# Attention over node tiles: the last products of a head pair carried into the next pair, keys projected ahead of queries, projections read bank by bank

## The edit

- Keys are projected first, into slot 0, and queries after them, into slot 1. Each has its own buffer, `kf` and `qf`.
- A projection signals each of its three banks, and ScalarE reads each bank as it is done. VectorE splits the first head's queries in two pieces, of 832 and 418 columns; the second head's at step 4 of the pair.
- The finals of a pair's last two groups, and their scalings, move into the next pair: behind its first two scores and into step 2 on TensorE, into steps 1 and 3 on VectorE. The last pair keeps them. The ring of row sums grows from 8 to 10 slots.
- The first pair is written out ahead of the loop. The small tile `stats` is placed elsewhere in SBUF.

```diff
-    SLOTS = 8
+    SLOTS = 10
...
-        qf = kf = sb("qkf", [128, N])
+        qf, kf = sb("qf", [128, N]), sb("kf", [128, N])
...
+            pair(0, False)
+            with e.Fori(1, MP - 1) as m:
                 pair(m, False)
             pair(MP - 1, True)
...
@@ TensorE @@
-                def linear(high, low, slot, free=None):
+                def linear(high, low, slot, done, free=None):
                     for b in range(3):
                         if free is not None:
                             e.wait_ge(at_v, free + b + 1)
@@ -1859,7 +1865,7 @@
                             for w, x in ((high, g.nTh), (high, g.nTl), (low, g.nTh)):
                                 ins = e.matmul(S[:, slot, b, 0:CW], w[:, k], x[:, k, cols], start=(k == 0 and w is high and x is g.nTh),
                                                stop=(k == KT - 1 and w is low))
-                    return ins
+                        ins.then_inc(done, 1)
...
                 def pair(m, last):
-                    e.wait_ge(qs_ok, 4 * m + 4)
                     e.wait_ge(k0v_ok, 3 * m + 3)
                     e.wait_ge(k0a_ok, m + 1)
+                    e.wait_ge(qs_ok, 6 * m + 4)
                     scores(0)
                     scores(1)
+                    if not opening(m):
+                        finals(m - 1, NT - 2)
                     for u in range(STEPS):
 
                         for b in range(3):
@@ -1911,48 +1919,59 @@
                             ins.then_inc(tt_mm, 1)
                         if u >= 2:
                             values(m, u // 2 - 1, u % 2)
+                        if u == 2 and not opening(m):
+                            finals(m - 1, NT - 1)
                         if u >= 4 and u % 2 == 0:
...
                         if u + 2 == NT:
                             e.wait_ge(k1_ok, 4 * m + 4)
+                            e.wait_ge(qs_ok, 6 * m + 6)
                         if u + 2 < STEPS:
                             scores(u + 2, free)
                         elif not last:
 
-                            high, low, done, c = ((wqh, wql, q_mm, 2), (wkh, wkl, k_mm, 4))[u + 2 - STEPS]
+                            high, low, done, c = ((wkh, wkl, k_mm, 4), (wqh, wql, q_mm, 2))[u + 2 - STEPS]
                             e.wait_ge(ws_ok, 4 * (m + 1) + c)
-                            linear(high, low, u % 2, free).then_inc(done, 1)
+                            linear(high, low, u % 2, done, free)
                     for part in range(2):
                         values(m, NT - 1, part)
-                    for gr in (NT - 2, NT - 1):
-                        finals(m, gr)
+                    if last:
+                        for gr in (NT - 2, NT - 1):
+                            finals(m, gr)
 
                 e.wait_ge(tw_ok, 2)
                 e.wait_ge(pad_ok, 4)
                 e.wait_ge(ws_ok, 4)
-                linear(wqh, wql, 0).then_inc(q_mm, 1)
-                linear(wkh, wkl, 1).then_inc(k_mm, 1)
+                linear(wkh, wkl, 0, k_mm)
+                linear(wqh, wql, 1, q_mm)
                 over_pairs(e, pair)
...
@@ ScalarE @@
+                def bank(out, slot, b, **kw):
+
+                    n = CW if b == 2 else CS
+                    return e.activation(out[:, b * CS:b * CS + n], S[:, slot, b, 0:n], ACT.Identity, **kw)
...
                 def queries(m):
 
-                    e.wait_ge(q_mm, m + 1)
-                    e.wait_ge(k1_ok, 4 * m)
-                    e.wait_ge(k0v_ok, 3 * m)
-                    wide(qf, 0, slice(0, 128), ACT.Identity, bias=qb[:, bass.ds(m, 1)], scale=DH ** -0.5).then_inc(qf_ok, 1)
+                    if not opening(m):
+                        e.wait_ge(qs_ok, 6 * m)
+                    for b in range(3):
+                        e.wait_ge(q_mm, 3 * m + b + 1)
+                        e.sem_inc(bank_started, 1)
+                        bank(qf, 1, b, bias=qb[:, bass.ds(m, 1)], scale=DH ** -0.5).then_inc(qf_ok, 1)
 
                 def keys(m):
-                    e.wait_ge(k_mm, m + 1)
-                    e.wait_ge(qs_ok, 4 * m + 4)
-                    wide(kf, 1, slice(0, 128), ACT.Identity, bias=kb[:, bass.ds(m, 1)]).then_inc(kf_ok, 1)
+                    if not opening(m):
+                        e.wait_ge(k1_ok, 4 * m)
+                        e.wait_ge(k0v_ok, 3 * m)
+                    for b in range(3):
+                        e.wait_ge(k_mm, 3 * m + b + 1)
+                        e.sem_inc(bank_started, 1)
+                        ins = bank(kf, 0, b, bias=kb[:, bass.ds(m, 1)])
+                    ins.then_inc(kf_ok, 1)
                     e.wait_ge(kf_ok, m + 1)
                     e.activation(kh[halves[1], 0], kf[halves[0]], ACT.Copy).then_inc(k0a_ok, 1)
 
@@ -1974,29 +1993,36 @@
                                 e.activation(A[:, s % 2, b * CS:b * CS + n], S[0:T, s % 2, b, 0:n], ACT.Exp,
                                              bias=nmax[:, s % 2:s % 2 + 1], accum_out=part[:, s % SLOTS, b:b + 1]).then_inc(exp_ok, 1)
                         if s == STEPS - 1 and not last:
-                            queries(m + 1)
+                            keys(m + 1)
                     if not last:
-                        keys(m + 1)
+                        queries(m + 1)
 
 
...
+                keys(0)
                 queries(0)
-                keys(0)
...
@@ VectorE @@
+                EDGE = 2 * CS
+
+                def split(m, h, cols, done):
+
+                    e.tensor_copy(qq[halves[h], h, cols], qf[halves[h], cols]).then_inc(qs_ok, 1)
+                    e.wait_ge(qs_ok, 6 * m + done)
+                    e.tensor_tensor(qq[halves[1 - h], h, cols], qf[halves[h], cols], qq[halves[h], h, cols].bitcast(F32),
+                                    ALU.subtract).then_inc(qs_ok, 1)
+
                 def queries(m):
 
-                    e.wait_ge(qf_ok, m + 1)
-                    for h in range(2):
-                        e.tensor_copy(qq[halves[h], h], qf[halves[h]]).then_inc(qs_ok, 1)
-                    e.wait_ge(qs_ok, 4 * m + 2)
-                    for h in range(2):
-                        e.tensor_tensor(qq[halves[1 - h], h], qf[halves[h]], qq[halves[h], h].bitcast(F32), ALU.subtract).then_inc(qs_ok, 1)
+                    e.wait_ge(qf_ok, 3 * m + 2)
+                    split(m, 0, slice(0, EDGE), 1)
+                    e.wait_ge(qf_ok, 3 * m + 3)
+                    split(m, 0, slice(EDGE, N), 3)
...
+                def heads(m, gr):
+
+                    e.wait_ge(f_mm, m * NT + gr + 1)
+                    for c in range(2):
+                        u = 2 * gr + c
+                        e.wait_ge(rc_ok, m * STEPS + u + 1)
+                        e.tensor_scalar(g.ao[:, u % NT, bass.ds(m * 128 + u // NT * DH, DH)], O[0:T, 1, c * DH:(c + 1) * DH],
+                                        rc[:, u % SLOTS:u % SLOTS + 1], None, ALU.mult).then_inc(ao_ok, 1)
+
                 def pair(m, last):
-                    for s in range(STEPS + 4):
+                    for s in range(STEPS + 4 if last else STEPS + 3):
...
                         if s == STEPS and not last:
+                            keys(m + 1)
+                        if s == STEPS + 1 and not last:
                             queries(m + 1)
-                        if s == STEPS + 1 and not last:
-                            keys(m + 1)
 
                         if s % 2 == 0 and s >= 4:
                             gr = s // 2 - 2
                             e.wait_ge(av_mm, m * NT + gr + 1)
                             e.tensor_copy(ot[:, gr % 2, 0:2 * T], O[:, 0, 0:2 * T]).then_inc(ot_ok, 1)
-                        if s % 2 == 1 and s >= 5:
-                            gr = s // 2 - 2
-                            e.wait_ge(f_mm, m * NT + gr + 1)
-                            for c in range(2):
-                                u = 2 * gr + c
-                                e.wait_ge(rc_ok, m * STEPS + u + 1)
-                                e.tensor_scalar(g.ao[:, u % NT, bass.ds(m * 128 + u // NT * DH, DH)], O[0:T, 1, c * DH:(c + 1) * DH],
-                                                rc[:, u % SLOTS:u % SLOTS + 1], None, ALU.mult).then_inc(ao_ok, 1)
+                        if s in (1, 3) and not opening(m):
+                            heads(m - 1, NT - 2 + s // 2)
+                        if s % 2 == 1 and s >= 5 and (last or s < STEPS):
+                            heads(m, s // 2 - 2)
+                        if s == 4:
+                            split(m, 1, slice(0, N), 5)
```

More of the change, by code:

```diff
@@ L1232, in join @@
         raw = g.raw_weights
+        g.stats_at, g.stats = nc.sbuf_base, sb("row_stats", [T, NT, 12])
         TR, O = ps("TR", [128, 2, 2, 512]), ps("O", [128, 2, 2, 512])
@@ L1437, in route @@
         vt = sb("vt", [T, 2, D])
+        assert nc.sbuf_base <= g.stats_at
         v_sent = [sem("v_sent0"), sem("v_sent1")]
@@ L1763, in attend @@
```

(34 more changed lines are left out.)

## The computation

```python
normed = _ln(x, n1_g, n1_b)                                        # 1250 x 768
Q  = (normed @ q_w + q_b).reshape(b, s, H, DH).transpose(0, 2, 1, 3)   # H = 12, DH = 64
Kt = (normed @ k_w + k_b).reshape(b, s, H, DH).transpose(0, 2, 1, 3)
attn = softmax(einsum('bhsd,bhtd->bhst', Q, Kt) / sqrt(DH), axis=-1)
...
attn_out = einsum('bhst,bhtd->bhsd', attn, V).transpose(0, 2, 1, 3).reshape(b, s, d)
```

## Where the time went without the edit

| | us |
|---|---|
| median of 3 runs | 3226.94 (3220.97 to 3230.5) |
| the profiled execution, time | 3228.72 |
| the profiled execution, span | 3227.2 |
| TensorE matmul busy | 2595.2 (80%) |
| VectorE busy | 1924.3 (60%) |
| ScalarE busy | 1117.4 (35%) |
| GpSimd busy | 851.9 (26%) |
| granted TensorE clock, mean over the span | 0.905 |
| first read of a projection (L1942) to the last exponential (L1974) | 2320.2 to 2961.6 |

### Its profile

One profiled execution on the slowest core, in us unless ns is written; L12 is line 12 of the kernel. 1 busy time (PEld: TensorE's weight loads), 2 busy tenths in 40 slices (PEclk: granted clock), 3 DMA queues, 4 the chain that ended last, 5 costly groups with the idle time before them and its releaser, 6 DMA issues. The chain is left out here.

```text
span 3227.2 us, 39825 instructions
## 1 busy us (share of the span) xinstructions
PE 2595.2 (80%) x14187; PEld 2235.9 (69%) x14187; DVE 1924.3 (60%) x3031; ACT 1117.4 (35%) x2133; POOL 851.9 (26%) x451
## 2 busy tenths in 40 slices
PE   2978888898696737888883897899698899889576
PEld 1757766785496736777883797444488898888576
DVE  4834444535589936989883323433387678668332
ACT  0124444420111125556662111111075567556021
POOL 2368888100054401333223000001112202210001
PEclk9989999999798968989986899899799999999788
DMA  4222222414232222222222332300100000001201
GB/s 138 96 52 11 11 11 11 78 34 156 84 106 88 71 105 90 73 73 73 79 81 82 115 110 88 118 18 15 28 19 18 18 0 18 18 0 42 85 27 59
DMA packets 179724, 193.77 MB, mean 60 GB/s; under 512 B 80400, under 2 KB 142982, under 8 KB 178377
## 3 DMA queue, kind: packets, MB, share of 16 engines
q1 hardware_dynamic: 84749, 147.29, 13.8%
q0 software_dynamic: 78944, 31.44, 5.8%
q10 hardware_dynamic: 15934, 13.88, 1.4%
HBM read 137.04 MB, written 61.31 MB: 61 GB/s over the span
## 5 line engine op out<-in xcount | busy, mean ns | idle before, releaser
L1200 PE MATMUL gr_acc<-gr_h,gr_ring 125*125 125x193 f32 x2400 | 435.3, 346 | 144.9 <-DVE gr_ring L1163 138.5
L1200 PEld LDWEIGHTS gr_acc<-gr_h,gr_ring 125*125 125x125 f32 x2400 | 423.6, 200 | 156.7 <-DVE gr_ring L1163 106.8
L1135 DVE SCALAR_TENSOR_TENSOR gr_ring<-gr_vb,as,gr_ring 125x1250 f32<-125x1250 f32 x120 | 225.7, 1882 | 67.0 <-ACT gr_ring L1101 67.0
L1974 ACT ACTIVATE at_A<-at_S,at_nmax 125x416 f32<-125x416 f32 x360 | 214.0, 611 | 66.6 <-DVE at_nmax L2013 66.6
L989 DVE CUSTOM_DVE_ANT_0 li_junk<-li_cnt,li_maskT 125x1250 f32<-125x1250 f32 x120 | 221.3, 1844 | 9.2 <-DMA li_cnt<-score_rows 5.5
L2020 DVE TENSOR_TENSOR at_pl<-at_S,at_ph 125x375 fp32r<-125x375 f32 x360 | 190.2, 583 | 60.6 <-ACT at_ph L1967 60.6
L1698 PE MATMUL ro_PR<-ro_basis,ro_stage 128*125 128x512 f32 x480 | 213.0, 594 | 0.0
L1163 DVE SCALAR_TENSOR_TENSOR gr_ring<-gr_ring,gr_cnt 125x1250 f32<-125x1250 f32 x120 | 210.8, 1757 | 0.0
L1101 ACT ACTIVATE gr_ring<-gr_ub,asad 125x1250 f32<-125x1250 f32 x120 | 160.7, 1340 | 109.5 <-PE gr_acc L1200 79.4
L2013 DVE TENSOR_REDUCE at_nmax<-at_S 125x1 f32<-125x1254 f32 x120 | 175.7, 1464 | 34.4 <-PE at_S L1873 24.9
L1119 ACT ACTIVATE gr_ring<-gr_ring 125x1250 f32<-125x1250 f32 x120 | 149.1, 1243 | 130.1 <-DVE gr_ring L1135 130.1
(11 more groups left out here) (385 smaller groups left out, 5999.9 us busy)
## 6 DMA issues: line engine op xcount, KB each, us to landing
gnn_h<-li_ho ACTq DMA_DIRECT2D x30, 375.0 KB
gr_h<-gnn_h SPq DMA_DIRECT2D x12, 937.5 KB
gnn_nodes<-gr_node POOLq DMA_DIRECT2D x12, 937.5 KB, 13.5
jo_node<-gnn_nodes SPq DMA_DIRECT2D x30, 375.0 KB
li_cnt<-score_rows SPq DMA_DIRECT2D x12, 610.4 KB
gr_ub<-score_uv SPq DMA_DIRECT2D x12, 610.4 KB
gr_vb<-score_uv SPq DMA_DIRECT2D x12, 610.4 KB
li_w<-in_L_gnn_W_dram SPq DMA_DIRECT2D x3, 2304.0 KB, 11.8
```

The costliest lines, as they stand in the source:

```text
L1135: e.scalar_tensor_tensor(out=ring[:, j % RING], in0=vb[:, j // NT], scalar=g.as02[:, j % NT, bass.ds(i * 2 + j // NT, 1)], in1=ring[:, j % ...
L1200: ins = e.matmul(acc[0:T, d // 2, d % 2 * 256:d % 2 * 256 + HC], ring[:, j % RING, tile(d)], h[:, p, s], start=(s == 0 and d % 2 == 0), st ...
L1974: e.activation(A[:, s % 2, b * CS:b * CS + n], S[0:T, s % 2, b, 0:n], ACT.Exp, bias=nmax[:, s % 2:s % 2 + 1], accum_out=part[:, s % SLOTS, ...
```

## A guess before measuring

The bound was taken to be each pair's end, where TensorE waits for VectorE's copy behind the key split. Five transitions at 5.1 us net (26 us) and 6 us at the opening made 32 us less: 3195 us, range 3186 to 3207.

## Measured

Change in run time: -0.74%.

| | before | after |
|---|---|---|
| median, us | 3225.18 (3220.97 to 3230.5, 4 runs) | 3201.49 (3198.28 to 3204.98, 4 runs) |
| ratio of the times, with 95% interval | | 0.9926 (0.9907 to 0.9945) |
| the profiled execution's span, us | 3227.2 | 3198.7 |

A forecast was written before the change was run, and what follows sets the result against it.

The forecast's parts named there:

- The main cause of the gain: At each pair's end, keys are split while TensorE projects the queries, about 10 us, leaving only the queries' last bank behind.
- From the projections to the first transposes: At each pair's end, 6.0 us in place of 15.1; 8.3 less after the second projection's 0.8 us delay.
- the term of 41.5 us for five turns: Over the five transitions between pairs, the claimed saving of 8.3 us each, before work moved into the pairs.
- At the opening: Before the first pair, wait from 8.44 to about 1.7 us, 1.6 of half clock gone, 2.3 split back: 6 us.
- Work moved into the pair costs nearly its length: Inside the pairs, with TensorE and VectorE nearly full, the second head's split costs 2.3 us and carried scalings 0.9.
- The second head's split of 2.3 us: Inside each pair on VectorE, 0.81 + 1.46 = 2.3 us of moved work, costing nearly its length.
- The carried scalings: Inside the pair on VectorE, two scalings of 0.47 us moved in from the pair before, costing 0.9 us.
- The way to slower, VectorE's delays counted three times: Inside pairs, split and scalings cost three times their length, some 9 us; key split still blocks: 3240 us, slower chance 0.02.

## Review

### Why the prediction was right, and where its terms were off

The main cause of the gain is the one forecast. At the end of a pair TensorE stood idle behind VectorE's 5.9 us subtraction of the keys (6.6 us in each of five turns, 8.4 at the opening). With the keys projected first, that subtraction runs while TensorE projects the queries, and only a short read and split follow the last product. TensorE's first scores for the next pair then come 2.6 us after the last projection product in place of 10.6, and at full clock in place of half (1.3 in place of 2.5 us to the row maximum). Five turns, each from one pair's last row maximum to the next pair's first, went together from 195.7 to 158.1 us. With the order of the two projections alone put back the kernel took 3231.4 us, against 3201.5 with the whole change and 3225.2 to 3226.6 before.

The gain isn't the sum of its parts. Each must hold for TensorE to find nothing to wait for: with each projection read whole instead of bank by bank, the kernel took 3223.6 us, and TensorE waited 3.7 us a turn for the queries. With the carried products put back at the end of their pair it took 3225.2 us, but there VectorE waited another 14 us in all behind its loop's jump, which the same edit didn't show with VectorE's loop written out; there putting them back cost 12.7 us (3191.4 to 3204.0), with 10.7 more in the turns and 7.1 in the traced stage as a whole. The late split of the second head's queries was not undone alone. Nor was the other way to shorten the wait tried: in every turn of both kernels the key subtraction runs beside GpSimd's and takes 5.9 us, and where GpSimd was held back, at the opening, it took 2.9. So, as an estimate from these two lengths, some 3 us of each old wait may have been open to that alone.

Point by point:

- *From the projections to the first transposes, 6.0 in place of 15.1 us, and 8.3 less per turn, as the second projection comes 0.8 us later.* Right where VectorE runs straight on: 5.9 us, and the two turns outside the loop are 8.7 us shorter (39.1 to 30.4), as the second projection came only 0.4 us later. In the three inside it only 6.7 (39.1 to 32.4). This step missed: the term of 41.5 us for five turns was 37.6. The prediction had nothing for VectorE's jump back. Its next instruction comes 2.8 to 3.0 us after the jump, in place of 0.3 before, and 1.9 to 2.1 us of that are bare. TensorE then idles for 3 us and runs a tile of scores at half clock, up to 1 us more, which is booked inside the pair. With VectorE's six pairs written out and no loop on it all five turns took 30.4 us, and the kernel 3191.4 us. By the Trainium skill, "Runtime: NRT & Kernel Launch", section "Instruction fetch mechanics", a taken branch to code outside the instruction memory's current window waits for a DMA fetch of it; the trace agrees for this jump, with one instruction packet in its 3.0 us, and the kernel before shows a jump of 0.3 us with no such packet.
- *At the opening, 8.3 us less wait and half clock, and one split of 2.3 us back.* The split comes back inside the first pair; the opening itself became 5.0 us shorter, not 8.3, and 1.2 of the 5.0 are luck, as the two projections ahead of it happened to run less at half clock. This term missed too, by more than half: from the last projection product to the first row maximum it became 3.8 us shorter (11.3 to 7.5). TensorE's wait fell from 8.44 to 4.68 us and not to 1.7, and the half clock of the first scores stayed (2.4 us to the maximum, 2.5 before). The query split, 2.6 us in the turns, took 7.1, because GpSimd split the other head's keys and the values beside it. With GpSimd held back there until the queries were split, the pieces took 2.6 us, the first scores came at full clock, the opening took another 3.7 us less, and the kernel 3196.9 us. By the Trainium skill, "SBUF — State Buffer", section "Who interferes with whom", a VectorE instruction with two inputs in SBUF contends with a GpSimd instruction that reads SBUF; the trace agrees, with 5.95 us for two key subtractions beside GpSimd and 2.94 alone.
- *Work moved into the pair costs nearly its length, 18.3 us in all.* 16.1 measured. The second head's split of 2.3 us cost 2.1 us in five pairs, nearly its length as forecast, and 2.6 in the second. The carried scalings, taken at 0.9 us a pair, cost at most 0.3: the first pair, which has none, grew by 1.9 us and the last, which has them, by 2.2. The four pairs inside the loop grew by 2.8 to 3.2 us, one with the longer split and three with slow scores after the jump.
- *The way to slower, VectorE's delays counted three times.* It didn't happen: 2.1 us for 2.3. A weaker form is real: where TensorE's wait for the second head's split, at step 4 of a pair, is followed by half clock, the pair loses another 1.1 to 1.3 us, and such pairs were seen in the trace of every variant but the one that reads each projection whole, though not in the new kernel's own.

The sum forecast was 32 us. By the traces it is 5.0 + 37.6 - 16.1 = 26.5 us, 25.3 without the luck at the opening, and the measured 23.7 us are that within run to run variation. So 3201.5 stands inside 3186 to 3207, above the likeliest 3195, for two waits that the prediction hadn't seen. Without VectorE's jump the kernel took 10.1 us less, of which the traces show 8.7 where the jump acts. Without GpSimd's splits beside VectorE's at the opening it took 4.6 us less; the trace shows 3.7 at the opening, but the time is not clear of noise and the rest of that traced stage lost nearly as much again.

### What to carry to other kernels

Where two products feed the same consumer and one needs the longer preparation, make that one first, so that it is prepared under the other; then read the second in the grain in which it is produced, and put nothing between it and its use. When a large wait goes, look at what can stand bare in its place: a loop's jump, another engine's work that slows the short preparation, a clock that falls in a shorter wait. And undo parts singly only with an eye on the trace: here putting the carried products back cost 23.7 us, and 12.7 once VectorE had no loop to jump in.

### What the runs showed of the hardware

- A loop's jump on VectorE cost 0.3 us in the kernel before and 2.8 to 3.0 us in the one after, with a body of 292 in place of 282 records in its queue. One packet of instructions falls into the long jump, none into the short one. Behind the jump of the kernel with the carried products put back (288 records) a second wait of 4.6 us came after one instruction, with another packet of instructions in it, while the weights' transfers had begun. What decides between these, size or place of the code, wasn't tried.
- VectorE and GpSimd slowed each other: two VectorE subtractions of 64x1250 took 5.95 us beside GpSimd's and 2.94 alone, GpSimd's two took 7.08 and 4.87, and a VectorE cast of 64x832 took 2.62 in place of 0.59.
- The clock's answer to a short wait isn't the same each time. With VectorE's pairs written out, TensorE's gap at step 4 of a pair was the same in the first and the third pair (1.8 us from one product to the next), yet a granted clock of 0.50 followed in the first, where step 6 took 4.9 us, and none in the third, where it took 3.7. The second pair's gap of 2.6 us wasn't followed by it either, and the fifth pair's wait of 2.84 us was.
